# Cache attention with scores over 64 partitions, and one row maximum in five taken from a 16-bit copy

### Which function is being tuned?

```python
q = (xn @ wq.T).reshape(T, 16, 8)
k = concat(cache_k, xn @ wk.T)          # 512 own keys, 77 context keys, some masked
v = concat(cache_v, xn @ wv.T)
scores = einsum("thd,khd->htk", q, k) * 8 ** -0.5
probs = softmax(scores, axis=-1)        # row maximum taken off before exp
out = einsum("htk,khd->thd", probs, v).reshape(T, 128) @ wo.T + bo
```

### What does the change do?

The matmuls of the wide maxima and of the scores use only the 64 partitions that hold the group's 32 (groups 0 and 1 the lower half, 2 and 3 the upper), where they used 128, most of them zeros. A score tile pairs groups gp and gp + 2, where it paired 2gp and 2gp + 1. From the third slot on, the tile of group 0 of each query chunk isn't reduced by VectorE: ScalarE copies it to SBUF as 16-bit, and when a slot's four copies are there, VectorE folds 512 columns to 32 in four steps of elementwise maxima over the four chunks at once, and reduces the rest. On TensorE and ScalarE these tiles are issued ahead of the half's score tile or exponential. A slot's maxima are joined when the first query chunk of the next slot has been reduced. The tables that interleave stages (ORDER) and that place dummy matmuls (AWAKE, 75 of them before, 66 after) are renewed.

```diff
+        def rows_of(g):
+            return slice(64 * (g // 2), 64 * (g // 2) + 64)
+        FOLDED_FROM = 2
+        FOLDED_TO = 32
+        def folded(tag, j, g):
+            return tag == "e" and j >= FOLDED_FROM and g == 0
...
-                    pe.matmul(t.ap, q, kw[:, j % KR, g], start=True, stop=True).then_inc(t.filled, 1)
+                    r = rows_of(g)
+                    pe.matmul(t.ap, qst[r, b, s, c * 128:(c + 1) * 128], kw[r, j % KR, g], start=True,
+                              stop=True).then_inc(t.filled, 1)
...
-                    g = 2 * gp + i
-                    keys = kbd[:, b, s, g * KC:(g + 1) * KC] if past else kw[:, j % KR, g, k * 128:(k + 1) * 128]
-                    mm = pe.matmul(t.wide[0:nk, i], keys, qst[:, b, s], start=True, stop=True)
+                    g = gp + 2 * i
+                    r = rows_of(g)
+                    keys = kbd[r, b, s, g * KC:(g + 1) * KC] if past else kw[r, j % KR, g, k * 128:(k + 1) * 128]
+                    mm = pe.matmul(t.wide[0:nk, i], keys, qst[r, b, s], start=True, stop=True)
...
+                    maxima = ahead(j, n)
+                    for m in maxima:
+                        if folded("e", m[0], m[2]):
+                            max_tile("e", *m)
+                    maxima = [m for m in maxima if not folded("e", m[0], m[2])]
                     score_tile("e", j, *keys[k], gp)
-                    maxima = ahead(j, n)
...
+                if tag == "e":
+                    if (c, g) == max_list(tag, j)[-1] and (j < FOLDED_FROM or j == B * SL - 1):
+                        joined(j)
+                    if (c, g) == max_list(tag, j)[len(groups_of(tag)) - 1] and j > FOLDED_FROM:
+                        joined(j - 1)
+            def joined(j):
...
+                if j >= FOLDED_FROM:
+                    at = wide[(j - FOLDED_FROM) % 2]
+                    for c in range(NC):
+                        ready(("mx", "e", j, c, 0))
+                    n = S // 2
+                    while n >= FOLDED_TO:
+                        link(v.tensor_tensor(at[:, :, 0:n], at[:, :, 0:n], at[:, :, n:2 * n], ALU.max))
+                        n //= 2
+                    v.tensor_reduce(Mn[:, j % 2].rearrange("p (c g) -> p c g", c=NC)[:, :, 0], at[:, :, 0:FOLDED_TO], AX.X,
+                                    ALU.max).then_inc(fold_done, 1)
...
+            def widened(j, c, g):
+                if j >= FOLDED_FROM + 2:
+                    act.wait_ge(fold_done, j - FOLDED_FROM - 1)
+                evac(("mx", "e", j, c, g), wide[(j - FOLDED_FROM) % 2][:, c])
...
+                    for m in ahead(j, n):
+                        if folded("e", m[0], m[2]):
+                            widened(*m)
                     t = full(("sc", "e", j, k, n % 2))
```

More of the change, by code:

```diff
@@ L90 @@
     ("pe", "rise"): (
[7 rows of a table removed]
[7 rows of a table added]
     ("pe", 4, 1): (
[2 rows of a table removed]
[2 rows of a table added]
     ("dve", "rise"): (
[3 rows of a table removed]
[L105 to L108, removed]
[3 rows of a table added]
+    ("dve", 2, 1): (4, 0, 3, 0, 0, 4, 0, 0, 0, 0, 0, 1, 0, 4, 1, 2, 0, 4),
+    ("dve", 3, 0): (1, 0, 1, 1, 2, 0, 0, 3, 5, 0, 4),
+    ("dve", 3, 1): (0, 0, 0, 0, 0, 5, 1, 0, 0, 0, 4, 2, 11, 0, 3),
+    ("dve", 4, 0): (
+        1, 1, 0, 3, 1, 0, 1, 2, 0, 0, 1, 0, 1, 1, 2, 0, 0, 0, 0, 0, 0, 0, 0, 0, 0, 0, 0, 1, 0, 0, 0, 1, 0,
+        0, 1),
     ("dve", 4, 1): (
-        0, 0, 0, 0, 2, 0, 1, 0, 0, 0, 0, 0, 0, 1, 0, 1, 0, 1, 0, 0, 0, 0, 1, 0, 0, 0, 1, 1, 1, 0, 0, 1, 0,
-        0, 0, 1, 0, 0, 2),
-    ("dve", "close"): (0, 0, 0, 0, 3, 1, 0, 0, 0, 0, 0, 6, 0, 0, 0, 4),
+        0, 0, 0, 0, 2, 0, 0, 0, 0, 1, 0, 0, 0, 1, 0, 2, 0, 0, 0, 0, 1, 0, 0, 1, 0, 0, 0, 2, 0, 1, 0, 0, 0,
+        0, 0, 0, 0, 0, 2, 1),
+    ("dve", "close"): (0, 0, 0, 0, 0, 4, 0, 0, 0, 4, 0, 0, 4, 0, 0, 0, 0, 2),
     ("act", "rise"): (
[3 rows of a table removed]
[L117 to L120, removed]
[3 rows of a table added]
+    ("act", 2, 1): (0, 1, 0, 1, 0, 0, 0, 0, 0, 0, 0, 1, 0, 6, 0, 1, 1, 3),
+    ("act", 3, 0): (0, 4, 1, 0, 0, 1, 0, 11, 0, 6, 0, 1),
+    ("act", 3, 1): (0, 0, 1, 3, 0, 1, 0, 0, 0, 3, 3, 12, 1),
+    ("act", 4, 0): (1, 0, 0, 0, 2, 3, 0, 0, 0, 1, 0, 0, 4, 1, 2, 0, 4, 2, 0, 3),
     ("act", 4, 1): (
-        0, 0, 0, 0, 2, 1, 0, 0, 0, 1, 0, 0, 1, 0, 0, 0, 0, 0, 0, 0, 1, 0, 0, 0, 1, 0, 0, 0, 0, 0, 0, 2, 0,
-        1, 0, 0, 0, 0, 0, 1, 2),
-    ("act", "close"): (6, 0, 0, 0, 2, 0, 1, 0, 0, 0, 3, 1, 1, 0, 0, 1),
+        0, 0, 0, 0, 2, 0, 0, 0, 1, 1, 0, 0, 0, 1, 1, 0, 0, 0, 0, 0, 0, 0, 0, 0, 0, 1, 0, 0, 1, 0, 0, 1, 1,
+        0, 0, 0, 0, 0, 0, 3),
+    ("act", "close"): (4, 2, 1, 1, 1, 2, 0, 0, 0, 1, 3, 0, 1),
 }
 AWAKE = {
[3 rows of a table removed]
[3 rows of a table added]
 }
@@ L220, in decoder @@
         stmp = [w[:, 896:1024] for w in (first, second)]
+        wide = [w[:, 0:1024].bitcast(F16).rearrange("p (c k) -> p c k", c=NC) for w in (first, second)]
         cross = onT[:, :, :].rearrange("p b (c d) -> p b c d", c=NC)
@@ L285, in decoder @@
         mx_ready = sem("mx_ready")
+        fold_done = sem("fold_done")
         p_used = sem("p_used")
@@ L586, in values @@
                 for g in range(G):
-                    buf = (p_taken[0] - 2 + g // 2) % 8
+                    buf = (p_taken[0] - 2 + g % 2) % 8
                     mm = pe.matmul(t.ap[32 * g:32 * g + 32], window(vst[0:nk, b, k], 4 * g + s),
-                                   big[0:nk, 2 * buf + g % 2], start=first, stop=last)
+                                   big[0:nk, 2 * buf + g // 2], start=first, stop=last)
                 if last:
@@ L1095, in maximum @@
                 b, s = j // SL, j % SL
+                if folded(tag, j, g):
+                    return
                 t = full(("mx", tag, j, c, g))
@@ L1104, in maximum @@
                 v.tensor_reduce(dst, src, AX.X, ALU.max).then_inc(t.drained, 1)
[L1105 to L1110, removed]
+                if tag == "e":
[4 more added lines that the diff above has]
+            def joined(j):
+                b, s = j // SL, j % SL
+                for g in groups_of("e"):
+                    if not folded("e", j, g):
+                        ready(("mx", "e", j, NC - 1, g))
+                if j >= FOLDED_FROM:
[8 more added lines that the diff above has]
+                                    ALU.max).then_inc(fold_done, 1)
+                    dve.wait_ge(fold_done, j - FOLDED_FROM + 1)
+                v.tensor_tensor(Mx[:, b, s].rearrange("p c (g j) -> p c g j", g=G)[:, :, :, 0],
+                                Mp[:, j % 2].rearrange("p (c g) -> p c g", c=NC),
+                                Mn[:, j % 2].rearrange("p (c g) -> p c g", c=NC), ALU.max).then_inc(mx_ready, 1)
             def shift(tag, j):
```

### What did one profiled run look like?

One profiled execution on the slowest core, in us unless ns is written; L12 is line 12 of the kernel. 1 busy time (PEld: TensorE's weight loads), 2 busy tenths in 40 slices (PEclk: granted clock), 3 DMA queues, 4 the chain that ended last, 5 costly groups with the idle time before them and its releaser, 6 DMA issues.

```text
span 434.1 us, 7492 instructions
## 1 busy us (share of the span) xinstructions
PE 394.3 (91%) x2871; PEld 209.9 (48%) x2871; DVE 286.9 (66%) x697; ACT 238.2 (55%) x360; POOL 38.7 (9%) x39
## 2 busy tenths in 40 slices
PE   8988977999998999889987888779999999999887
PEld 3663624534785667656664435223333333333346
DVE  4356634653466763476558577998599999966476
ACT  1425553275413427365866562756866655687845
POOL 3930011000000100010001200111000000010020
PEclk9999989699999999999999999999999999999999
DMA  7900000000000000300100010000000000000001
GB/s 224 376 3 15 2 0 2 0 2 0 0 2 5 11 2 21 114 2 2 38 14 2 8 33 14 0 3 0 26 0 14 8 7 0 2 1 2 0 2 48
DMA packets 9144, 10.87 MB, mean 25 GB/s; under 512 B 3835, under 2 KB 8085, under 8 KB 8725
## 3 DMA queue, kind: packets, MB, share of 16 engines
q1 hardware_dynamic: 9109, 10.39, 7.3%
HBM read 7.45 MB, written 0.52 MB: 18 GB/s over the span
## 4 chain that ended last, share of the span: by engine, by line
PE 68%; DVE 19%; ACT 6%; issue 4%; POOL 0%; SPq 0%; DMA 0%; DVEq 0%; ACTq 0%; POOLq 0%
PE one L588 8%; PE one L837 7%; DVE Mn L1104 6%; PE pair L569 6%; PE one L560 4%; PE one L261 3%; PE one L487 3%; PE pair L851 3%; PE one L851 3%; PE one L908 2%; PE one L492 2%; PE one L817 2%; PE pair L638 2%; PE one L503 2%; PE one L558 2%
## 5 line engine op out<-in xcount | busy, mean ns | idle before, releaser
L1555 ACT ACTIVATE big<-pair 128x1024 f32<-128x1024 f32 (+1 forms) x80 | 79.1, 1021 | 40.2 <-PE pair L569 39.8
L1104 DVE TENSOR_REDUCE Mn<-one 128x1 f32<-128x512 f32 x128 | 80.5, 682 | 13.1 <-PE one L560 13.1
L560 PE MATMUL one<-kw,qst 128*128 128x512 f16 x128 | 43.0, 383 | 8.0 <-DVE Mn L1104 7.4
L588 PE MATMUL one<-big,vst 128*32 128x512 f32 (+1 forms) x320 | 42.6, 605 | 0.8 <-ACT PT L1538 0.6
L569 PE MATMUL pair<-qst,kw 128*128 128x512 f16 x128 | 37.7, 380 | 0.0
L1805 POOL TENSOR_TENSOR rstd<-veps,neghalf 128x4 f32<-128x4 f32 x12 | 12.2, 1018 | 259.7 <-DVE veps L1045 259.7
L1424 DVE TENSOR_TENSOR big<-one,params 128x512 f32<-128x512 f32 x32 | 21.5, 687 | 18.4 <-PE one L891 18.4
L837 PEld LDWEIGHTS one<-params,big 128*128 128x128 f32 x256 | 30.8, 192 | 4.5 <-issue 4.2
L837 PE MATMUL one<-params,big 128*128 128x128 f32 x256 | 31.3, 275 | 0.0
L560 PEld LDWEIGHTS one<-kw,qst 128*128 128x128 f16 x128 | 12.4, 97 | 35.7 <-DVE Mn L1104 23.0
L1409 DVE TENSOR_TENSOR big<-one,big 128x512 f32<-128x512 f32 x24 | 15.4, 685 | 20.4 <-PE one L870 20.4
(11 more groups left out here) (308 smaller groups left out, 759.8 us busy)
## 6 DMA issues: line engine op xcount, KB each, us to landing
kw<-kst SPq DMA_DIRECT2D x64, 32.0 KB, 1.8
params<-par_dram SPq DMA_DIRECT2D x1, 1408.0 KB, 14.3
params<-par_dram SPq DMA_DIRECT2D x1, 1116.0 KB, 9.6
params<-par_dram SPq DMA_DIRECT2D x1, 1024.0 KB, 11.4
params<-par_dram SPq DMA_DIRECT2D x1, 904.0 KB, 4.6
halves<-half_dram SPq DMA_DIRECT2D x1, 800.0 KB, 7.7
params<-par_dram SPq DMA_DIRECT2D x1, 526.0 KB, 14.9
X<-x_dram SPq DMA_DIRECT2D x2, 256.0 KB, 3.1
```

Of the source, the lines that this page charges most:

```text
L560: pe.matmul(t.ap, q, kw[:, j % KR, g], start=True, stop=True).then_inc(t.filled, 1)
L588: mm = pe.matmul(t.ap[32 * g:32 * g + 32], window(vst[0:nk, b, k], 4 * g + s), big[0:nk, 2 * buf + g % 2], start=first, stop=last)
L1104: v.tensor_reduce(dst, src, AX.X, ALU.max).then_inc(t.drained, 1)
L1555: a.activation(big[0:nk, 2 * buf:2 * buf + 2], t.wide[0:nk], ACT.Exp, scale=SCALE).then_inc(t.drained, 1)
```

### How long did it take before?

| | before |
|---|---|
| time, median of 3 | 435.58 us (435.14 to 435.98) |
| the profiled execution | 435.85 us, span 434.1 us |
| TensorE busy | 394.3 us, 91% of the span |
| VectorE busy | 286.9 us, 66% |
| ScalarE busy | 238.2 us, 55% |
| GpSimd busy | 38.7 us, 9% |
| mean granted TensorE clock | 0.988 of full |

### Faster or slower?

The change makes the kernel slower by 0.9%, where 2.1% faster was forecast.

What follows compares the result with a forecast made beforehand. From 320 to 380 us TensorE and VectorE were taken as nearly full; with overlap VectorE bounds, and after 380 us TensorE. Sum: 435.6 - 6 - 3 = 426.5 us as written, range 419.5 to 434.5.

Steps and rivals of the forecast that it cites:

- The overlap of matmuls on two partition halves: TensorE, 320 to 380 us: score matmuls on separate row halves and banks overlap, saving at least 0.43 us a step.
- The prices of the operations: VectorE's fold 2.0 us, 0.5 a step; ScalarE's copy near 592 ns a step; one wide reduction 0.62 us.
- the forecast's 0.12 us a step: VectorE's net saving: 0.62 us for one wide reduction less 0.5 for the fold; 0.8 us in 20.
- the conversion of work into time: 285–380 us: VectorE needs 17.7 us for what takes 20; half to two thirds counted as gain, 6 us.
- The 3 us behind the maxima: After 380 us, TensorE full: twelve steps save up to 5 us, ScalarE's exponentials leave about 3.
- The forecast's way to slower: Halves do not overlap, TensorE stays full, folds stall it 0.5 us for six slots: about 438.5 us; slower overall 0.15.

### Why was the prediction wrong?

**The main cause.** The forecast gain did not come, and the kernel got slower, 438.3 us against 434.4, because VectorE's fold of the 16-bit copies costs most of its length and more than the copies save. The changed kernel with the fold's operations taken out, and all else left, took 429.6 us at the same mean clock: the fold costs 8.7 us of the 12.3 that six folds of 2.05 us last. With the 64-partition matmuls alone and no copies the kernel took 432.5 us, so handing every fifth maximum to ScalarE is worth only 2.9 us (432.5 to 429.6) before the fold is paid. The overlap gave 2.6 us: 2.6 and 2.9 gained and 8.7 lost make 3.2 of the net loss of 3.9. All these kernels ran at a lower mean clock than the kernel before (0.969 to 0.974 against 0.988), which has a price of its own, estimated below.

**The overlap of matmuls on two partition halves was forecast, called the weak point, and held.** Two pairs of 512-column matmuls run in 0.60 us where one pair took 0.59. With it alone TensorE's busy time in the fourth slot (five steps of up to 128 keys) fell from 15.79 to 13.60 us, 0.44 us a step where 0.43 was forecast, but the kernel gained only 2.6 us (435.1 to 432.5).

**The prices of the operations were right.** The forecast had 2.0 us for a fold and 0.59 for a copy; the trace has 2.05 and 0.60. VectorE's work in a slot fell by 0.93 us (15.04 to 14.11, fourth slot), a little more than the 0.5 to 0.6 that the forecast's 0.12 us a step makes over four or five steps.

**The step that failed was the conversion of work into time.** The forecast had it that with TensorE out of the way VectorE's work, averaged over the steps, sets the length of the stage from 285 to 380 us (17.7 us of work for what took 20), and took half to two thirds of that as gain, 6 us. Measured in the fourth slot with the clock full, the length went from 16.16 to 16.38 us while VectorE's work shrank, and VectorE's idle time doubled, from 1.1 to 2.3 us. Over the first six slots, which is that stage, the profiled executions took 109.5 us before and 111.9 after, some of it from falls of the clock (below). The average hides that the two sides fall in different places. What is taken off lies in every step: 64 partitions and copies without the fold took the slot to 14.75 us, and there 2.66 us less work than with 64 partitions alone (14.92 to 12.26) shortened it by only 0.86 us, because other waits end last in those steps: 0.27 us in most steps for the next tile, and in one step of the slot over 1 us on ScalarE, which then has two copies and two exponentials. What is added lies in one place of VectorE's queue, and the free time around it can't take it up: the fold made the slot 1.63 us longer (14.75 to 16.38) for 1.85 us of work. TensorE can't bridge it: with three banks for maxima it stops 0.90 and 0.29 us in that step. Cutting the fold into four pieces among the next maxima left the slot at 16.38 us and the kernel at 438.1 us, so it is the work in that neighbourhood, not the single piece.

**The 3 us behind the maxima** (the last steps have only scores, exponentials and values) came as 2.2 where they were undisturbed: the last eleven steps took 26.75 us before and 24.53 with the 64-partition matmuls alone. With the fold they took 26.04, as the last slot's fold (384.9 to 386.9 us) now reaches into them; with its operations taken out they took 24.52. The forecast's sum, 435.6 - 6 - 3, makes 426.6 and not 426.5; nothing hangs on that.

**The clock was not in the forecast.** The median of the mean granted clock went from 0.988 to 0.969. Executions of one kernel, the one with only the new tables, ran from 432.3 us at 0.996 to 437.1 at 0.976; at that slope the loss of 0.019 would be 4.6 us, an estimate, and more than the net loss of 3.9. Executions at one mean clock point the same way: at 0.980 three of the changed kernel took 436.2 to 436.3 us and three of the kernel before 435.6 to 435.9. In the trace of the changed kernel the clock fell to 1.2 GHz in two later steps of the stage, at 334 and 375 us: one took 4.63 us, where it took 3.17 with the fold's operations taken out, the other 5.96, where it took 4.69 with the fold in pieces, both at full clock. So at one clock the two kernels are about level, with nothing left of the forecast gain: the fold takes back what overlap and copies bring, and that the result is slower and not level goes along with the lower clock. A lower clock alone doesn't make the kernel slower than before: with the 64-partition matmuls alone it fell to 0.974 and the kernel was still faster, and without the fold it stood at 0.97 and the kernel took 429.6 us. Dummy matmuls put in to hold it raised it to 0.979 and cost 8.6 us. No run changes the clock and nothing else, so its share stays an estimate.

**The forecast's way to slower** named 438.5 us by folds that stall TensorE 0.5 us each while the halves do not overlap. The stall was right in kind and larger, 0.90 and 0.29 us in the step shown by the trace; but the halves did overlap, so that its 438.5 us lies close to the measured 438.3 is luck.

Open: whether a fold in places where VectorE waits would be free. In a step of the profiled execution of the changed kernel, at 342.9 us, VectorE has waited 1.13 us just ahead of the reduction behind which the fold is queued, but a kernel with the fold ahead of it wasn't tried. How much of the clock's loss belongs to the folds is open too: between 320 and 380 us two falls stand in the trace of the whole change and one in that with the fold in pieces, and none with the fold over 128 partitions or without a fold, but each is one execution.

### What carries over to other kernels?

When work moves between engines, price it per step and by its place in the in-order queue, not as an average: time taken off spreads over steps where another wait ends last, while time put back in one place of a queue that has no free time around it is paid for the most part (here 8.7 of 12.3 us). A run that leaves out the put-back work (429.6 against 438.3 us) shows this at once. Part changes that were bundled may have opposite signs: the 64 partitions alone were 0.5% faster, the copies and fold alone 1.0% slower, both at a lower mean clock than before (0.974 and 0.98, where it was 0.988).

### What did the hardware show?

- Matmuls of 64 partitions in opposite halves start within 10 ns of each other and both run in their usual 376 to 387 ns. Going to them from a 128-partition matmul of 308 columns costs about 0.10 us (0.24 instead of 0.14 us to the next start).
- Where matmuls overlap, TensorE is busy for less time, and the mean granted clock of the kernel is lower: with the 64-partition matmuls alone TensorE's busy time in 340–360 us went from 19.58 to 17.78 us and the median of the mean clock from 0.988 to 0.974, with the whole change to 16.28 us and 0.969. Not in each place: in that window the clock stayed at 1.00 in both.
- Ten executions of one and the same kernel differed by 4.8 us (432.3 to 437.1), and the granted clock differed along with them (0.996 to 0.976).
